# Graph phase: hidden chunk 1 directly behind chunk 0, and gelu 1 in front of the relu

### Which function is being tuned?

```python
# graph layer, xn = layernorm(x)
d = degree ** -0.5;  norm_adj = adj * d[:, :, None] * d[:, None, :]
x = x + relu(norm_adj @ (xn @ W.T + b))
# expert layer, xf = layernorm(x)
H = gelu(xf @ W1 + b1)                      # 512 hidden
probs = softmax(H @ Wg + bg);  assign = argmax(probs)
for e in range(8):
    out += where(assign == e, probs[:, e:e+1] * (H @ Wd[e] + bd[e]), 0)
x = x + out
```

### Which lines change?

On TensorE, chunk 1 of the hidden layer goes from behind the logits transposes to directly behind chunk 0; the order of the rest stays: linear, logits, adjacency transposes, chunks 2 and 3. On ScalarE, gelu 1 goes from behind the relu to directly behind gelu 0.

```diff
--- before.py
+++ after.py
@@ -604,6 +604,7 @@
                 nxt, cur, one, two, three = (group(k, c + d) for d in (1, 0, -1, -2, -3))
                 if two:
                     hidden_chunk(two, 0)
+                    hidden_chunk(two, 1)
                 if nxt and not two and not (isinstance(k, int) and c == A_FIRST):
                     adj_transposes(nxt)
                 if isinstance(k, int) and c == 0:
@@ -614,8 +615,6 @@
                     linear(cur)
                 if three:
                     logits(three)
-                if two:
-                    hidden_chunk(two, 1)
                 if nxt and two:
                     adj_transposes(nxt)
                 if two:
@@ -795,14 +794,13 @@
                     normalize1(nxt, 2)
                 if two:
                     gelu(two, 0)
+                    gelu(two, 1)
                 if isinstance(k, int) and c == 0:
                     fold_copy()
                     act.wait_ge(ffn_in, 16 * 4)
                     act.copy(w1_hi[:], w1_sb[:]).then_inc(w1_split, 1)
                 if cur:
                     relu(cur)
-                if two:
-                    gelu(two, 1)
                 if nxt:
                     normalize1(nxt, 3)
                 if nxt and two:
```

### Where does the old version spend its time?

How to read it: one execution, slowest core, us unless ns; L and a number is a source line. 1 busy time by engine, 2 the same in 40 slices (tenths; PEclk the granted TensorE clock), 3 DMA queues, 4 the chain that set the end, 5 groups by cost and what they waited for, 6 DMA issues and landing times.

```text
span 493.5 us, 14633 instructions
## 1 busy us (share of the span) xinstructions
PE 478.3 (97%) x3400; PEld 399.2 (81%) x3401; DVE 420.6 (85%) x1953; ACT 342.3 (69%) x725; POOL 361.1 (73%) x408
## 2 busy tenths in 40 slices
PE   6899999999999999999989999999999999999995
PEld 6777877777777777787658999999999999999995
DVE  5999999999999999999958887777777777777773
ACT  2588988988998898898766555555555555555551
POOL 3535877887887878787877777787877865665666
PEclk9999999999999999999999999999999999999999
DMA  8449244244234234201244443333333322322111
GB/s 218 115 128 258 85 116 119 72 114 120 69 111 120 78 102 121 79 23 34 76 117 108 101 104 93 96 91 102 112 106 100 89 80 83 83 80 76 46 43 32
DMA packets 68808, 48.15 MB, mean 98 GB/s; under 512 B 8963, under 2 KB 64391, under 8 KB 68752
## 3 DMA queue, kind: packets, MB, share of 16 engines
q1 hardware_dynamic: 58832, 29.66, 24.4%
q0 software_dynamic: 8416, 17.52, 10.2%
q10 hardware_dynamic: 1504, 0.35, 0.4%
HBM read 29.35 MB, written 18.60 MB: 97 GB/s over the span
## 4 chain that ended last, share of the span: by engine, by line
PE 47%; POOL 35%; issue 13%; DVE 2%; DMA 1%; ACT 0%; SPq 0%; POOLq 0%; ACTq 0%; DVEq 0%
POOL table L464 18%; POOL pow_out L443 10%; PE ps_h L652 6%; PE ps_h L654 6%; PE ps_h L653 6%; PE ps_a L666 6%; PE ps_f L666 6%; PE ps_u L666 6%; PE ps_g L666 6%; POOL rows L448 6%; PE ps_x L641 3%; DMA adj_in<-in_adj_dram 1%; POOL rows L455 1%; POOL out_dram L494 1%; POOLq L289 0%
## 5 line engine op out<-in xcount | busy, mean ns | idle before, releaser
L494 POOL DMA_INDIRECT out_dram<-result,token x135 | 134.0, 993 | 38.6 <-issue 31.3
L826 ACT ACTIVATE hidden_q<-ps_h,b_col 128x512 f32<-128x512 f32 (+1 forms) x136 | 92.9, 683 | 87.0 <-PE ps_h L654 86.2
L464 POOL DMA_INDIRECT table<-rows,index x128 | 126.1, 985 | 35.0 <-issue 35.0
L779 ACT ACTIVATE hidden<-ps_h,b_col 128x512 f32<-128x512 f32 x128 | 84.9, 689 | 3.6 <-PE ps_h L567 3.6
L652 PE MATMUL ps_h<-yhat_hi,w_hi 128*128 128x512 f32 (+1 forms) x136 | 64.7, 475 | 0.3 <-ACT hidden_q L826 0.3
L565 PE MATMUL ps_h<-x2hat_hi,w_hi 128*128 128x512 f32 x128 | 59.4, 464 | 1.7 <-issue 0.8
L443 POOL TENSOR_TENSOR pow_out<-pow_in,minus_half 128x8 f32<-128x8 f32 x32 | 52.7, 1648 | 9.7 <-DVE pow_in L1026 9.7
L448 POOL TENSOR_TENSOR rows<-pow_in,minus_half 128x4 f32<-128x4 f32 x32 | 33.3, 1042 | 32.4 <-DVE pow_in L1026 32.4
L654 PE MATMUL ps_h<-yhat_hi,w_lo 128*128 128x512 f32 (+1 forms) x136 | 53.4, 393 | 0.0
L653 PE MATMUL ps_h<-yhat_lo,w_hi 128*128 128x512 f32 (+1 forms) x136 | 53.1, 391 | 0.0
L566 PE MATMUL ps_h<-x2hat_lo,w_hi 128*128 128x512 f32 x128 | 50.6, 395 | 0.0
(11 more groups left out here) (145 smaller groups left out, 1187.2 us busy)
## 6 DMA issues: line engine op xcount, KB each, us to landing
rows_b<-table SPq DMA_DIRECT2D x135, 69.5 KB
x_in<-in_x_dram SPq DMA_DIRECT2D x32, 256.0 KB, 3.3
adj_in<-in_adj_dram SPq DMA_DIRECT2D x32, 256.0 KB, 3.7
out_dram<-result,token POOLq DMA_INDIRECT x135, 2.3
wd_sb<-in_L_ffn_Wd_dram SPq DMA_DIRECT2D x4, 512.0 KB, 8.2
table<-rows,index POOLq DMA_INDIRECT x128, 2.9
table<-filler SPq DMA_DIRECT2D x9, 69.5 KB
bd_all<-in_L_ffn_bd_dram SPq DMA_DIRECT2D x1, 512.0 KB, 7.1
```

The lines of the kernel that those rows point to most:

```text
L464: pool.indirect_dma_start(table, bass.IndirectOffsetOnAxis(ap=index[:, n % UR, t:t + 1], axis=0), rows[:, n % UR, t], None).then_inc(scatt ...
L494: pool.indirect_dma_start(out_rows, bass.IndirectOffsetOnAxis(ap=token[:, q.slot, t:t + 1], axis=0), result[:, q.slot, t], None, bounds_ch ...
L779: act.activation(hidden[:, c], ps_h[c % 2][:], ACT.Gelu, bias=b1_col[:, c:c + 1]).then_inc(h_sb, 1)
L826: act.activation(hidden_q[:, q.slot2, c, q.cols], ps_h[c % 2][:, q.cols], ACT.Gelu, bias=b1_col[:, c:c + 1]).then_inc(bh_sb, 1)
```

### How long did it take before?

| | |
|---|---|
| median of 3 runs | 494.99 us (494.91 to 496.01) |
| the profiled execution, its own time | 495.37 us |
| its span in the profile | 493.5 us |
| TensorE busy, 60 to 180 us | 120.00 of 120 us |
| VectorE busy, 60 to 180 us | 118.64 of 120 us |
| ScalarE busy, 60 to 180 us | 107.51 of 120 us |
| GpSimd busy, 60 to 180 us | 95.34 of 120 us |
| TensorE busy, 290 to 493 us (expert phase) | 197.94 of 203 us |
| VectorE busy, 290 to 493 us | 151.56 of 203 us |

### What was predicted before the run?

The prediction took a loop through TensorE and VectorE in the graph phase as the bound: 7.16 us plus 0.70 us for chunk 1 gives 7.86 us. Over about 29 iterations, 494.99 + 16.6 gives about 511 us, range 505 to 515.

### What happened to the run time?

New time over old: 1.0344, so slower.

The changed kernel takes 512.49 us (median of 5 runs, 512.02 to 512.71) against 495.49 us in the runs of the kernel before beside it: ratio 1.0344, 95% interval 1.0331 to 1.0358, 17.0 us more. The profiled execution has a span of 510.4 us.

A forecast was written before the change was run, and what follows sets the result against it.

The forecast's parts named there:

- A loop sets the pace, and it has 0.13 us to spare: Graph phase: ranks to logits on TensorE, reduction to `chosen` on VectorE, back to ranks; 7.16 us against 7.29 us an iteration.
- the crossing: Where VectorE's result leads back to TensorE: the ranks were said to start 0.06 us after `chosen` ends.
- Chunk 1 adds 0.70 us to it: On TensorE, chunk 1 moves ahead of linear and logits, making that loop 7.86 us, 0.57 us above the present iteration.
- 29 iterations, 16.6 us: Graph phase: 0.57 us more in each of about 29 iterations with the whole pipeline running, 16.6 us in all.
- The later relu costs nothing: On ScalarE, relu behind gelu 1 adds no time: ScalarE works about 0.89 of the time; `agg` is needed only next iteration.
- The way to the other side: TensorE's work is the limit; chunk 1's first matmul saves 0.09 us in 30 iterations, about 492.3 us; chance of faster 0.06.

### Why was the prediction right?

The main cause is the place of chunk 1 on TensorE: ahead of the logits it lengthens a loop between TensorE and VectorE from 7.16 to 7.89 us in an iteration that took 7.29 us. The forecast was 511 us (505 to 515), the measured time 512.49 us against 495.49 us.

- *A loop sets the pace, and it has 0.13 us to spare.* The prediction added TensorE's way from the ranks to the logits, VectorE's way from the reduction to `chosen`, and two hand-overs, to 7.16 us. The sum was right. After the change it gives 7.89 us, with both engines waiting at the crossings in every iteration: VectorE for the logits 13.2 us in 23 iterations of a 180 us window, against 0.9 us before. With the adjacency transposes put ahead of the logits in the kernel before, the kernel took 504.92 us and 7.64 us an iteration; the loop sum had said 7.59 us, though there a wait of chunk 3 for gelu 1 comes out nearly as long and may carry a part of it.
- *It was luck that the sum came out so well, and the crossing was named one step early.* The prediction let the loop cross to TensorE where the ranks wait for `chosen`, and took 5.03 us from the ranks to the logits. In 22 of 24 iterations of the kernel before that way takes 4.88 or 4.89 us, since TensorE is not waiting there. The iteration it used was one of two in which the transposes behind the ranks had to wait for the fourth x2hat tile, which VectorE writes right after `chosen`; after the change they start 0.06 us behind that tile in all 23 iterations, and the way takes 5.73 us = 5.03 + 0.70. From a common iteration the same sum would have been 7.02 us, the loop with chunk 1 in it 7.72 us, and the forecast some 4 us lower: still in the range, but with a sum that is 0.14 us short.
- *Chunk 1 adds 0.70 us to it.* Right: it takes 0.70 us in the trace of after. 7.86 us for an iteration was forecast, 7.88 measured.
- *29 iterations, 16.6 us.* It came to 17.0 us. Between the first and the last ranks the span grew by 16.0 us, in 27 intervals of some 0.6 us each, ahead of them by 0.5 us and behind them by 0.4 us. So the count was two too high and the parts outside the steady iterations were left out; the two nearly cancel.
- *The later relu costs nothing.* Right for this change: with the TensorE half alone the kernel took 512.65 us, the same. But the reason given, that ScalarE works only some 0.9 of the time, was weak. A busy share says nothing about the room in a loop. The gelu half alone made it 520.21 us, since gelu 1 then waits for a chunk that comes late and everything in ScalarE's queue waits behind it. In the whole change that half is harmless because chunk 1 comes early too, and because ScalarE has 7.5 / 23 = 0.33 us an iteration to spare ahead of its copy of x2.
- *A second loop was not seen.* With the logits ahead of linear in the changed kernel, the first loop is open, and the first loop alone would have let all of the loss come back. It was 503.56 us. The rest was a loop from linear over the relu, the fourth xhat tile, the copy of adj, two gelus and the copy and low part of x2 to chunk 0. With the fourth xhat tile put into ScalarE's idle time ahead of the relu, the kernel took 495.99 us. The same tile moved in the changed kernel gave 512.14 us, nothing. So the second loop lies close below the first, and the first one alone sets the changed kernel.
- *The way to the other side* was that TensorE's own work is the limit, and that a chunk with no transpose ahead of it saves 0.09 us. The first half fits the kernel before, where the ranks follow each other at 7.26 to 7.28 us in 21 of 24 intervals whether VectorE waits or not. The second does not come out. The chunk is shorter: 0.70 us behind another chunk (160.58 to 161.28 in the trace of after) against 0.79 us behind the transposes (152.35 to 153.14 before). But the adjacency transposes now follow the logits transposes, which are the same kind of work, and start 0.43 us after them (162.17 to 162.60), where chunk 1 started 0.35 us after them (159.41 to 159.76). From the start of chunk 0 to the start of chunk 2, with the same work between, TensorE takes 3.18 us before (157.71 to 160.89) and 3.18 us after (159.78 to 162.96). So the reorder saves TensorE nothing, and the kernel with both loops open, at 7.29 us an iteration, is no faster than the kernel before.

The queues explain why the order of the program counts so much. In the trace of the changed kernel VectorE stands idle 0.57 us ahead of the logits while the xhat tiles behind it in its queue, which do not need them, wait too. The Trainium skill, page "TensorE: Matmul & The Clock Gate", section "Architectural detail: the array is 16× 32×32, not 1× 128×128", calls ScalarE's and VectorE's queues strict FIFO; the trace agrees, by that 0.57 us.

### What carries over to other kernels?

In a software pipeline whose busiest engines have hardly an idle moment, write down each loop that leads back to its own start one iteration later, add it up from start to start in the trace, and compare it with the iteration: the difference is all that a reordering may put into it. Read the parts from an iteration in which the loop is tight, with both hand-overs at their shortest: in the others an early arrival makes a part look shorter (4.89 us here in place of 5.03). Work that is independent on one engine belongs into the shadow of another engine's answer, not ahead of the question; here 0.70 us of matmuls, taken out of such a shadow, cost 0.59 us an iteration. When one loop is opened, look for the next: two edits that are each worth little or half can be worth everything together, and a half of a change can cost more than the whole.

### What did the runs show that was not expected?

The chain of waits did not name the loop before the change. By engine, the page of before and that of after (shares of the span):

```profile
PE 47%; POOL 35%; issue 13%; DVE 2%; DMA 1%; ACT 0%; SPq 0%; POOLq 0%; ACTq 0%; DVEq 0%
```

```profile
PE 80%; DVE 12%; issue 4%; DMA 1%; POOL 1%; ACT 0%; SPq 0%; DVEq 0%; ACTq 0%
```

Before, the chain went back through the graph phase on GpSimd, which in fact waited for VectorE in 24 iterations of the 180 us window for 16.3 us together. The likely reading, not tested, is that with several chains of nearly the same length the view picks one of them; after the change, with the loop clear above the rest, it walks the loop.

TensorE was most likely the limit before, and the starts of its matmuls say more about that than its busy share. The share was 180.00 of 180 us, but the ends are modelled and overlap the next start, so a short wait would not show. In the trace of after, one matmul chain ends at 156.73 us by the model and the ranks wait 0.32 us, while matmuls of a chunk follow each other at 0.23 us, so the array could have gone on some 0.15 us earlier than the gap shows. In the kernel before the ranks start 0.24 us after the last matmul of the chunk ahead starts (162.15 to 162.39), so there is no such wait in that iteration. From 60 to 240 us 21 of the 24 intervals between ranks are 7.26 to 7.28 us; the other three, 7.37 to 7.41 us, make the mean 7.29 us. In the last two iterations of that stretch VectorE waited for the logits, up to 0.5 us, and the interval stayed at 7.27 us. So in these two VectorE had room while the pace did not change. No run made TensorE's work shorter to test this.
